# A token mixer, attention and top-2 expert kernel: start, handover to the experts and per-batch instruction order rewritten

### What does this kernel compute?

```python
# token mixer: AFT with a masked position bias
ew = exp(w_bias * local_mask); ek = exp(k)
y = sigmoid(q) * (ew @ (ek * v)) / (ew @ ek)
h = layernorm(y @ out_w + out_b + flatten(x)) * ln_g + ln_b

# attention on a = layernorm(h), 16 heads of 16
S = Q @ K.T / 4
W_tau = softmax(S)
W_sigma = 1 / ((1 + |S| / beta) ** 2 + t ** 2); W_sigma /= W_sigma.sum(-1)
f = 0.5 * (W_tau @ V) + 0.5 * (W_sigma @ V)
h = h + a + ln_w * norm(f @ Wo.T + bo) + ln_b

# experts on tokens = layernorm(h): T = 16384 tokens, 8 experts, capacity C = 2 * T / 8
gates = softmax(tokens @ wg); idx1, idx2 = the two best experts of a token
loc1 = cumsum(mask1) - mask1
loc2 = cumsum(mask2) - mask2 + sum(mask1)      # second choices queue behind all first choices
eo = gelu(disp @ w_gate) @ w_down              # disp: the tokens in their slots
h = h + g1 * keep1 * eo[f1] + g2 * keep2 * eo[f2]
```

### Which lines change?

Start: ten of the initial loads are counted apart and waited for by VectorE alone, the first two loads of x are issued right behind them, the constant rows of the stacks are filled by GpSimd instead of VectorE, and the zero pages and the empty slot tables are written without a wait in this block (their source tiles are first overwritten in batch 0, which waits for them). Tower: the step of every engine begins at another place of the cycle, the row maxima run further ahead of the other scores, SyncE issues store and load of a stack next to each other and the three maxima rows behind them, `gate` comes later among the magnitudes on VectorE, and the four scatters stand ahead of `polynomial(1)` on GpSimd instead of behind it. The last steps scatter 3, 3, 1, 2, 2, 2, 1 and 1 batches where it was 2 in each of seven and 1 in the last. Handover: the separate block is gone; its work runs inside the experts' block, where ScalarE's queue loads the first expert's weights at once, GpSimd's gathers wait for the first expert's table alone, and VectorE computes the low part of the first weights instead of GpSimd.

```diff
--- before.py
+++ after.py
@@ -32,6 +32,7 @@
...
-    first = nb - 15 + 2 * (i.c - (nb - 4))
-    return [Batch(n) for n in range(first, min(first + 2, nb))]
+    first, count = {nb - 4: (nb - 15, 3), nb - 3: (nb - 12, 3), nb - 2: (nb - 9, 1), nb - 1: (nb - 8, 2), nb: (nb - 6, 2),
+                    nb + 1: (nb - 4, 2), nb + 2: (nb - 2, 1), nb + 3: (nb - 1, 1)}[i.c]
+    return [Batch(n) for n in range(first, first + count)]
...
+                for dst, src in loads[:EARLY]:
                     sp.dma_start(dst, src, allow_slow_non_contiguous=True).then_inc(s_w, 16)
-                sp.wait_ge(s_w, 16 * len(loads))
+                for b in range(2):
+                    sp.dma_start(xb[b][0:64, :], x[b:b + 1].rearrange("a c m -> (a c) m")).then_inc(x_in[b], 16)
+                for dst, src in loads[EARLY:]:
+                    sp.dma_start(dst, src, allow_slow_non_contiguous=True).then_inc(s_wb, 16)
                 sp.wait_ge(s_z, 1)
...
-                sp.wait_ge(s_zd, 32 + 32 * (PAD * dm // (P * 1024)))
...
                                    base=-1, pattern=[[1, P]], channel_multiplier=-1).then_inc(s_c1, 1)
+                pool.wait_ge(s_c1, 2)
+                for b in range(2):
+                    pool.memset(k_stack[b][96:128, :, :], 1.0).then_inc(s_k, 1)
+                    pool.wait_ge(s_k, 2 * b + 1)
+                    pool.memset(q_stack[b][96:128, :, :], 0.0).then_inc(s_k, 1)
+                    pool.wait_ge(s_k, 2 * b + 2)
...
                 for b in range(2):
-                    fills += [(xb[b][64:65, :], 1.0), (k_stack[b][96:128, :, :], 1.0), (q_stack[b][96:128, :, :], 0.0)]
+                    fills += [(xb[b][64:65, :], 1.0)]
...
-                dve.wait_ge(s_w, 16 * (12 + 5 + len(rows)))
+                dve.wait_ge(s_w, 16 * EARLY)
...
@@ -487,19 +495,17 @@
                 def step(i, nb):
                     if has(i + 4, nb) and i.c + 4 >= 2:
                         load_x(i + 4)
+                    if has(i + 2, nb):
+                        store_qk(i + 2)
+                    if has(i + 2, nb):
+                        load_stacks(i + 2)
                     if has(i + 1, nb):
                         load_maxrow(i + 1)
-                    if has(i + 2, nb):
-                        load_stacks(i + 2)
+                    if has(i + -1, nb):
+                        store_x2(i + -1)
                     if has(i + -1, nb):
                         store_h2(i + -1)
-                    if has(i + 3, nb):
-                        store_qk(i + 3)
-                    if has(i + -1, nb):
-                        store_x2(i + -1)
-
-                load_x(Batch(0))
-                load_x(Batch(1))
+
                 turns(sp, nb, step, ahead=4)
...
+                    on(C, -1, weighted, 1, 0)
+                    on(C, -1, weighted, 1, 1)
+                    on(C, -1, raw_scores, 7)
+                    on(B, 2, num, 0)
+                    on(M, 0, max_scores, 13)
+                    on(C, -1, shifted_scores, 7)
+                    on(M, 0, max_scores, 14)
+                    on(M, 0, raw_scores, 0)
+                    on(C, -1, weighted_transposed, 1)
+                    on(B, 2, num, 1)
+                    on(M, 0, max_scores, 15)
+                    on(C, -1, weighted, 2, 0)
+                    on(C, -1, weighted, 2, 1)
+                    on(B, 2, mix_out, 0)
+                    on(M, 0, max_transposed)
+                    on(C, -1, weighted_transposed, 2)
+                    on(B, 2, mix_out, 1)
+                    on(C, -1, weighted, 3, 0)
+                    on(C, -1, weighted, 3, 1)
+                    on(X, 1, project_v)
                     on(D, -2, x2_transposed)
                     on(M, 0, raw_scores, 1)
+                    on(A, 3, kv, 0)
+                    on(X, 1, max_scores, 0)
                     on(M, 0, shifted_scores, 0)
-                    on(A, 3, kv, 0)
-                    on(C, -1, weighted, 3, 0)
                     on(M, 0, raw_scores, 2)
+                    on(D, -2, logits)
                     on(M, 0, shifted_scores, 1)
-                    on(C, -1, weighted, 3, 1)
-                    on(D, -2, logits)
+                    on(X, 1, max_scores, 1)
+                    on(C, -1, weighted_transposed, 3)
+                    on(B, 2, x1_transposed)
+                    on(M, 0, shifted_scores, 2)
+                    on(X, 1, max_scores, 2)
                     if counted:
                         positions(counted, i + -2 if D else None)
-                    on(B, 2, x1_transposed)
-                    on(C, -1, weighted_transposed, 3)
                     on(M, 0, raw_scores, 3)
+                    on(M, 0, shifted_scores, 3)
+                    on(X, 1, max_scores, 3)
                     on(B, 2, project, 0, counted)
                     on(A, 3, kv, 1)
-                    on(X, 1, max_scores, 0)
+                    on(X, 1, max_scores, 4)
...
@@ -831,6 +837,8 @@
 
                 def qk_bias(n, c):
...
+                        normalise(i + 2, 0, a_half, hn, "hn_ready", ("hg_ready",))
+                    on(X, 1, v_bias)
+                    on(M, 0, magnitudes, 1)
                     if B:
                         stats(i + 2, 1, lambda lt: h1[:, lt, :], "h1_ready", 1, 1)
+                    on(X, 1, head_max, 0)
                     on(A, 3, ekv_tile, 0)
-                    if choice:
-                        choose(choice, i + -3)
                     if B:
                         normalise(i + 2, 1, lambda lt: h1[:, lt, :], x1, "x1_ready", ("hx0_ready", "x1t_full"))
                     on(D, -2, keep_logits)
+                    on(X, 1, head_max, 1)
                     on(M, 0, magnitudes, 2)
-                    on(X, 1, v_bias)
+                    on(X, 1, head_max, 2)
+                    on(C, -1, norm_quad, 3)
                     if counted:
                         count(counted)
+                    on(M, 0, magnitudes, 3)
+                    on(X, 1, head_max, 3)
                     if counted:
                         gate(counted, counted_last(i, nb), spent)
-                    on(M, 0, magnitudes, 3)
-                    on(C, -1, norm_quad, 3)
-                    on(X, 1, head_max, 0)
+                    on(X, 1, head_max, 4)
+                    on(X, 1, head_max, 5)
                     on(M, 0, magnitudes, 4)
-                    on(X, 1, head_max, 1)
+                    on(X, 1, head_max, 6)
+                    on(B, 2, part_high)
+                    on(X, 1, head_max, 7)
+                    on(A, 3, ekv_tile, 1)
+                    on(M, 0, magnitudes, 5)
+                    on(X, 1, head_max, 8)
+                    on(B, 2, part_mid)
+                    on(X, 1, head_max, 9)
                     if counted:
                         place(counted)
-                    on(X, 1, head_max, 2)
-                    on(A, 3, ekv_tile, 1)
-                    on(X, 1, head_max, 3)
...
@@ -1309,6 +1319,11 @@
                         if there:
                             what(i + d, *args)
 
+                    on(M, 0, polynomial, 2)
+                    on(B, 2, residual, (ring + 2) % 4)
+                    on(M, 0, polynomial, 3)
+                    on(M, 0, polynomial, 4)
+                    on(B, 2, remainder)
...
@@ -1316,56 +1331,13 @@
                     on(C, -1, attention_norm, (ring + 3) % 4)
                     on(X, 1, polynomial, 0)
                     on(A, 3, mixer_norm)
-                    on(X, 1, polynomial, 1)
                     for n in scattered_in(i, nb):
                         scatter(n, block_of(n, nb))
-                    on(X, 1, polynomial, 2)
-                    on(A, 3, residual, (ring + 3) % 4)
-                    on(X, 1, polynomial, 3)
-                    on(X, 1, polynomial, 4)
-                    on(A, 3, remainder)
+                    on(X, 1, polynomial, 1)
...
-def finish_routes(nc, g):
-
...
-            def _(dve):
...
-            @block.sync
-            def _(sp):
-                sp.wait_ge(r_counts, 1)
-                for e in range(ne):
-                    n = sp.value_load(n1i[0:1, e:e + 1], min_val=0, max_val=cap)
-                    base = e * 2 * cap
-                    sp.dma_start(slot_dram[0][bass.ds(n + base, cap), :].rearrange("(a m) o -> a (m o)", a=16),
-                                 slot_dram[1][base:base + cap, :].rearrange("(a m) o -> a (m o)", a=16)).then_inc(r_joined, 16)
-                sp.wait_ge(r_joined, 16 * ne)
-                for e in range(ne):
-                    base = e * 2 * cap
-                    sp.dma_start(slots[:, e, :, :].rearrange("p j o -> p (j o)"),
-                                 slot_dram[0][base:base + cap, :].rearrange("(p j) o -> p (j o)", p=P)).then_inc(r_table, 16)
-                sp.wait_ge(r_table, 16 * ne)
...
+                def load_slots(e):
+                    base = e * 2 * cap
```

(134 more changed lines are left out.)

113 lines of the change are left out of this document (17 added, 96 removed).

### Where does the old version spend its time?

The page is one execution under the profiler, slowest core; times in us unless marked ns, Lnnn a source line. Parts: engine busy times, 40 slices in busy tenths (PEclk is TensorE's granted clock), DMA queues, the critical chain, the costliest instruction groups (busy, mean ns, idle before and its releaser), DMA issues. The chain is left out here.

```text
span 4841.2 us, 99749 instructions
## 1 busy us (share of the span) xinstructions
PE 4362.8 (90%) x32896; PEld 3388.3 (70%) x32896; DVE 3246.6 (67%) x6440; ACT 2944.0 (61%) x4250; POOL 2762.1 (57%) x2508
## 2 busy tenths in 40 slices
PE   4999999989989988998998998745999999999998
PEld 3666666656666666665665666525999999999997
DVE  3788887768777777786776877643555555555554
ACT  1899988878878877887887887741222222222221
POOL 1555666656656665665665665654555555555553
PEclk8999999999999999998999999877999999999999
DMA  3333333323333322333332333303233233232222
GB/s 99 60 79 67 76 73 65 69 55 78 67 63 61 76 58 65 69 69 61 69 69 54 74 70 62 60 14 87 49 57 62 45 63 63 43 63 45 45 46 33
DMA packets 185681, 300.70 MB, mean 62 GB/s; under 512 B 38180, under 2 KB 158246, under 8 KB 171942
## 3 DMA queue, kind: packets, MB, share of 16 engines
q1 hardware_dynamic: 127910, 228.02, 22.2%
q0 software_dynamic: 57344, 67.41, 8.9%
HBM read 170.80 MB, written 123.21 MB: 61 GB/s over the span
## 5 line engine op out<-in xcount | busy, mean ns | idle before, releaser
L1625 ACT ACTIVATE h_f<-h_ps 128x512 f32<-128x512 f32 x512 | 305.3, 599 | 997.8 <-PE h_ps L1593 980.4
L1001 DVE TENSOR_REDUCE rmax<-b_ps 128x2 f32<-128x512 f32 x1024 | 703.4, 687 | 273.4 <-PE b_ps L611 264.0
L1527 POOL DMA_INDIRECT out<-eo,out_id x256 | 434.7, 1698 | 509.1 <-DMA out<-eo,out_id 322.0
L1277 POOL TENSOR_SCALAR zb<-z_sb,slope,offset 128x512 f32<-128x512 f32 x512 | 409.4, 800 | 540.3 <-DVE z_sb L1025 506.1
L864 ACT ACTIVATE u_sb<-u_sb,one 128x1024 f32<-128x1024 f32 x512 | 588.2, 1149 | 143.1 <-POOL u_sb L1281 130.3
L1025 DVE TENSOR_SCALAR z_sb<-raw_ps 128x1024 int32<-128x1024 int32 x512 | 624.0, 1219 | 70.3 <-PE raw_ps L631 35.3
L1281 POOL TENSOR_TENSOR u_sb<-zb 128x512 f32<-128x512 f32 x512 | 533.6, 1042 | 122.1 <-POOL zb L1277 110.9
L1605 PE MATMUL o_ps<-w_hi,ht_hi 128*128 128x256 f32 x2048 | 581.4, 284 | 0.0
L1605 PE MATMUL o_ps<-w_lo,ht_hi 128*128 128x256 f32 x2048 | 576.7, 282 | 0.0
L1605 PE MATMUL o_ps<-w_hi,ht_lo 128*128 128x256 f32 x2048 | 576.0, 281 | 0.0
L852 ACT ACTIVATE p_sb<-sh_ps 128x1024 f32<-128x1024 f32 x512 | 518.1, 1012 | 78.9 <-PE sh_ps L631 58.9
(11 more groups left out here) (169 smaller groups left out, 9509.4 us busy)
## 6 DMA issues: line engine op xcount, KB each, us to landing
qk_dram<-qkp SPq DMA_DIRECT2D x384, 128.0 KB
q_stack<-qk_dram SPq DMA_DIRECT2D x384, 128.0 KB
k_stack<-qk_dram SPq DMA_DIRECT2D x64, 384.0 KB
xb<-in_x SPq DMA_DIRECT2D x64, 256.0 KB, 4.3
k_stack<-qk_dram SPq DMA_DIRECT2D x64, 256.0 KB
out<-h SPq DMA_DIRECT2D x64, 256.0 KB, 10.8
x_dram<-x SPq DMA_DIRECT2D x64, 256.0 KB, 4.1
w_raw<-in_w_experts SPq DMA_DIRECT2D x8, 2048.0 KB, 8.3
```

Source lines behind the costliest of these rows:

```text
L1001: dve.tensor_reduce(rmax[:, slot(h), :], b_ps[:, :].rearrange("p (l m) -> p l m", l=2), AX, ALU.max)\
L1277: pool.tensor_scalar(zb[:, :], z_sb[b][:, 1, :], slope[:, h:h + 1], offset[:, h:h + 1], ALU.mult, ALU.add)\
L1527: pool.indirect_dma_start(out=out, out_offset=bass.IndirectOffsetOnAxis(ap=out_id[q.b][:, j:j + 1], axis=0), in_=eo[q.b][:, j, :], in_offs ...
```

### How fast was the old version?

| | before |
|---|---|
| time, median of 3 executions | 4833.82 us (4832.0 to 4836.78) |
| the profiled execution: its own time | 4842.9 us |
| its span | 4841.2 us |
| TensorE clock granted, mean | 0.948 of full |
| busy: TensorE | 4362.8 us (90%) |
| busy: VectorE | 3246.6 us (67%) |
| busy: ScalarE | 2944.0 us (61%) |
| busy: GpSimd | 2762.1 us (57%) |
| first write of a zero page issued; first load of x issued | 18.25 us; 32.97 us |
| store of the last batch's x2 issued | 3238.9 us |
| VectorE begins the block that joins the tables | 3279.35 us |
| first weight load of the experts issued; its data used | 3297.56 us; 3306.07 us |
| TensorE busy from 1000 to 2900 us | 1712.66 of 1900 us, clock 0.94 |

### What was predicted before the run?

The prediction took TensorE to bound the tower, with short gaps behind every engine. Its terms summed as 4833.8 - 46 - 10 - 22 = 4756 us, with a range of 4705 to 4818 us.

### Did it help?

Change in run time: -2.8%.

The kernel after takes 4697.9 us (4691.96 to 4702.25) against 4835.3 us before: a ratio of 0.9715 with a 95% interval of 0.9698 to 0.9732, 137 us less. The profiled execution has a span of 4698.1 us where it was 4841.2 us, 143.1 us less.

A forecast was written before the change was run, and what follows sets the result against it.

The forecast's parts named there:

- Step 1: Tower: scatters one GpSimd pair earlier and `gate` one magnitude later remove nearly all of VectorE's 58.2 us wait: -46 us.
- Step 2: Start: only issuing the other loads stands before the tower's barrier, first matmul near 26 instead of 36.55 us: -10 us.
- Step 3: Handover to the experts: earlier weights and gathers, low parts on VectorE, 18 us; one batch fewer to scatter, 4 us: -22 us.
- Step 4: Tower: the new order of the maxima was taken as neutral, with no time gained or lost.
- The strongest case against: Tower: maxima starting before their stacks land cost TensorE 2 us or more per batch, 128 us, about 4884 us; slower 0.07.

### Why was the prediction wrong?

**The main cause.** The change made the kernel 137 us faster, and about 105 us of it come from the new order of the tower's instructions taken as a whole; with the new start and handover but the tower's old orders the kernel took 4804.58 us. In the 48 batches of the loop the same 17377 matmuls were busy 2131.22 us before and 2033.32 us after, 97.9 us less, while TensorE's idle time fell from 224.2 to 214.9 us. The granted clock rose from 0.94 to 0.98 of full over the loop. In each of the loop's six trips of eight batches, three hold `gate` and the jump back to the loop's start and five are ordinary. Before, 23 of these 30 ordinary batches ran in part at half speed (a granted clock of 0.50, 1.2 of 2.4 GHz), after the change 2. Single waits got shorter: `shifted_scores` waited 6.1 us in five ordinary batches for ScalarE's exponential, up to 1.4 us at a time. After the change that wait is gone there, and TensorE's longest is 0.7 us. That it was this wait which brought the clock down is not shown, as the last section says.

**How much of it is the clock by itself.** With the matmuls of `q_tok` issued twice in the kernel before, an estimated 69 us more work, the kernel got 8 us faster: the loop went from 2355.42 to 2330.40 us as the clock went from 0.94 to 0.96. The same added work in the kernel after changed nothing (4693.64 us), so it is free where the clock is full, and the 25 us are put down to the clock. For the step from 0.94 to 0.98 that makes about 50 us of the loop's 107.2. This is an estimate by proportion from one execution of each kernel, and a rough one, as two executions of the same loop differed by 9 us. The ordinary batches bear it out. In the kernel before, 7 of them ran at full clock and took 45.5 us on average, and the 23 others took 46.9 us. Over 23 batches that is 33 of the 56 us that the ordinary batches gained. The rest, about 57 us of the loop by this estimate, is the new order at equal clock. It shows where the clock was full before as well: those 45.5 us became 44.6 us, and five batches ahead of the loop, without scatters, took 218.2 us before and 215.8 us after. TensorE's busy time alone would have put nearly all of the gain on the clock; the test with added work suggests that about half of the time that the lower clock takes would have been waiting time anyway.

**Step 1, the wait in `gate`: -46 us. Wrong, and this is the step on which the sum rested.** The wait itself was forecast rightly: with the whole change it went from 58.2 to 3.4 us. Scatters one pair earlier and `gate` one magnitude later give 41 us of that, as they took it to 17.3 us when they were made alone in the kernel before. But the prediction then let TensorE keep most of the wait, because of the 6.98 us that TensorE lost behind one such wait. With these two moves alone the kernel became 10 us slower, 4847.38 us. The loop's 18 batches with gates gained 17.6 us, and its 30 ordinary ones lost 30.8 us, a cost to which the prediction gave no term. Nor did TensorE stand less in the batches with gates of the trip compared: it was idle 19.8 us before and 20.3 us after the change, as other waits took the place of this one. With the scatters put back to their old place in the kernel after, `gate` waited 19.3 us and the kernel took 4699.5 us, no more than without that wait.

**Step 2, the start: -10 us. Right.** The first matmul moved from 36.55 to 25.61 us, 10.9 us.

**Step 3, the handover: -22 us. Right.** From the last store of x2 to the first expert matmul it was 79.8 us and is 57.6 us, 22.2 us less. Its two parts came out too: 17.0 us behind the last scatter (18 forecast) and 5.2 us ahead of it (4 forecast). Both ends alone gave 32.7 us. That is partly luck, because this run kept the old distribution of the last scatters, and its first matmul started at 21.5 us, 4 us earlier than with the whole change.

**Step 4, the new order neutral. Wrong, and this is what put the time outside the range.** The prediction took the reordered instructions of the tower as worth nothing. The new orders together gave about 105 us, while the two moves of the first step alone gave nothing. It weighed waits of the maxima and of the stacks, and took TensorE's busy time as given. It is not: 47.45 us a batch were partly matmuls at half speed. The row that tells it stood on the page, a mean clock of 0.94 from 1000 to 2900 us with 90% busy. At 0.94 the loop's 2355 us hold about 141 us of lost clock, and the prediction gave this no term. The two waits that it did weigh, 146.2 and 21.8 us, are those of weight loads, which overlap matmuls. From 500 to 2900 us the matmuls themselves waited 48.7 us for the maxima and 16.1 us for the stacks. After the change (second row) they waited longer for the maxima, in a faster kernel, so this wait could not have told the sign:

```profile
PE b_ps L611 <- DVE rmax L1001: 48.7, 88, 1.5
PE b_ps L617 <- DVE rmax L1009: 121.3, 204, 3.1
```

The Trainium skill ("TensorE: Matmul & The Clock Gate", HAM oscillation) describes this gate: idle gaps between bursts of matmuls drop the clock to half, and the wall-clock penalty is put at half of the throttled time. By that rule the clock's part would be an estimate of about 96 us here (0.06 of 2355 us less 0.02 of 2248 us). The trace agrees with the two levels. The test with added work gave about half of the 96 us, and the measurement decides.

**The strongest case against.** Maxima that start before their stacks land were named as the way to a slower kernel, 128 us. The danger is real and larger: with SyncE issuing the maxima ahead of the stacks again, the kernel took 5375.6 us, with 312.8 us of waiting for stacks in 1900 us. The change avoids it by the order of SyncE's queue, which the prediction did not follow.

**What stays open.** Which line of the five orders keeps the clock up was not separated, nor what the moved loop boundary gives by itself. The batches with gates gave 51 of the loop's 107 us, with the clock up from 0.91 to 0.97 in the trip compared, and no run says whether the shorter wait in `gate` has a part in that. The two moves of the first step were not run apart. The jump back shows as "issue" time on VectorE in the trips compared, 6.6 us before and 3.3 us after, and no run isolates it.

### What carries over to other kernels?

Before costing a wait, look at the granted clock of the stage. Where it is below 1.00, TensorE's busy time is not a fixed amount of work, and another order of the same instructions can gain more than the removal of the longest wait. A long wait in the list, on an engine that is not the bottleneck, is worth only what undoing it alone shows: here 41 us of waiting went, 17.6 us came back where they had stood, and the moves that did it cost 30.8 us elsewhere. A cheap test for the clock is to issue some matmuls twice at the wait; if more work does not lengthen the kernel, the work of TensorE is not what limits it. And when one stream is made to run ahead, follow the queue that feeds it first.

### What did the runs show of the hardware?

The clock fell with TensorE 93% busy. Five times in 233 us it waited 1.1 to 1.4 us in `shifted_scores`, and stretches at half clock followed in four of these five batches, as here, where the mean clock is 0.98 over the 12 us around such a wait, 0.54 over the next 7 us and 0.50 over the first 6 of these:

```profile
1266.80 0.61 PE L631 MATMUL sh_ps<-q_stack,k_stack 99*128 99x256 bf16 x4 [1.08 <-ACT p_sb L852]
```
```profile
1256.00:1268.00 12.00, 10.36 (x93) 6.71 (x93) 7.82 (x12) 10.16 (x16) 10.72 (x10) 0.98 0.10 21
1268.00:1275.00 7.00, 6.46 (x22) 4.97 (x21) 4.73 (x8) 5.97 (x8) 5.23 (x6) 0.54 0.15 42
1268.00:1274.00 6.00, 5.46 (x17) 4.23 (x16) 4.18 (x8) 5.01 (x7) 4.50 (x5) 0.50 0.09 25
```

The waits of 3 us and more, as the batches with gates have them, were not needed for that. After the waits in `shifted_scores` were cut by 1.08 us of added matmuls, the mean clock of the ordinary batches was 0.99. But the length of one wait does not decide it either. In the remaining one of the five batches (1181.45 to 1226.91 us) TensorE waited as long and the clock was 1.00. With the scatters put back in the kernel after, it waited up to 1.4 us in each of five batches at a clock of 1.00. And with the two moves alone in the kernel before, no wait there was longer than 1.1 us and the clock was 0.96. What tips it stays open.
